# Low query parts and mask of an attention stage on 32x32 pieces of the array

**Profile.** The page is one execution under the profiler, slowest core; times in us unless marked ns, Lnnn a source line. Parts: engine busy times, 40 slices in busy tenths (PEclk is TensorE's granted clock), DMA queues, the critical chain, the costliest instruction groups (busy, mean ns, idle before and its releaser), DMA issues. The chain is left out here.

```text
span 2887.8 us, 81829 instructions
## 1 busy us (share of the span) xinstructions
PE 2732.6 (95%) x34480; PEld 1829.3 (63%) x34480; DVE 2041.3 (71%) x2970; ACT 1968.8 (68%) x2648; POOL 64.2 (2%) x105
## 2 busy tenths in 40 slices
PE   4979999997899959999999999999999999999989
PEld 2558888886444436666666666666666666666644
DVE  5544343433333259999999999999999999999954
ACT  3632222222433259999999999999999999999941
POOL 0000000001000010000000000000000000000000
PEclk9989999998899979999999999999999999999989
DMA  4046666674532294374374374373374373344354
GB/s 135 0 157 228 229 214 239 213 245 156 158 122 91 88 225 112 102 169 105 97 175 100 96 174 102 96 174 101 98 173 101 101 170 100 104 109 102 94 200 155
DMA packets 155162, 404.87 MB, mean 140 GB/s; under 512 B 49056, under 2 KB 90016, under 8 KB 130272
## 3 DMA queue, kind: packets, MB, share of 16 engines
q1 hardware_dynamic: 141824, 352.97, 41.7%
q0 software_dynamic: 13024, 47.45, 6.9%
HBM read 316.41 MB, written 83.95 MB: 139 GB/s over the span
## 5 line engine op out<-in xcount | busy, mean ns | idle before, releaser
L1724 DVE TENSOR_TENSOR at_plo<-at_e,at_phi 128x1024 f16<-128x1024 f32 x1024 | 1254.7, 1225 | 109.2 <-ACT at_phi L1700 79.5
L1697 ACT ACTIVATE at_e<-at_psS 128x1024 f32<-128x1024 f32 x1024 | 1061.8, 1037 | 115.3 <-PE at_psS L1661 114.8
L1677 PE MATMUL at_psO<-at_v,at_phi 128*128 128x129 f16 x8192 | 785.3, 221 | 1.8 <-issue 1.1
L1679 PE MATMUL at_psO<-at_v,at_plo 128*128 128x65 f16 x8192 | 771.7, 193 | 1.5 <-issue 1.3
L1677 PEld LDWEIGHTS at_psO<-at_v,at_phi 128*128 128x128 f16 x8192 | 726.8, 97 | 72.3 <-issue 18.3
L1679 PEld LDWEIGHTS at_psO<-at_v,at_plo 128*128 128x128 f16 x8192 | 721.7, 98 | 54.7 <-issue 1.8
L1700 ACT ACTIVATE at_phi<-at_psS 128x640 f16<-128x640 f32 x1024 | 738.7, 721 | 0.0
L1661 PE MATMUL at_psS<-at_qa,at_ks 128*128 128x512 f16 x2048 | 532.1, 383 | 1.1 <-issue 1.1
L585 PE MATMUL ga_psO<-l_emx,ga_colsT 128*128 128x260 f16 x4096 | 459.0, 273 | 0.0
L1648 PE MATMUL at_psS<-at_qb,at_ks 64*64 64x512 f16 x2048 | 405.5, 389 | 30.6 <-DMA at_kd<-k_high 28.9
L585 PEld LDWEIGHTS ga_psO<-l_emx,ga_colsT 128*128 128x128 bf16 x4096 | 394.1, 97 | 57.7
(11 more groups left out here) (115 smaller groups left out, 1428.3 us busy)
## 6 DMA issues: line engine op xcount, KB each, us to landing
at_v<-v_parts SPq DMA_DIRECT2D x64, 1032.0 KB, 5.5
ga_rows<-in_adj SPq DMA_DIRECT2D x32, 2048.0 KB, 9.2
mask_tiles<-ga_mask SPq DMA_DIRECT2D x32, 1024.0 KB, 11.0
at_mask<-mask_tiles POOLq DMA_DIRECT2D x64, 512.0 KB, 19.9
at_ks<-k_high SPq DMA_DIRECT2D x64, 512.0 KB, 5.4
at_ks<-k_low SPq DMA_DIRECT2D x64, 512.0 KB, 7.0
at_kd<-k_high SPq DMA_DIRECT2D x64, 256.0 KB, 7.5
v_parts<-qkv_v SPq DMA_DIRECT2D x64, 129.0 KB, 2.0
```

The source lines that it names most:

```text
L1677: nc.tensor.matmul(o_cols, phi[:, g % PB, qc], v[:, k, kt * VC:(kt + 1) * VC], start=j == 0 and r == 0 and q % OB == 0, stop=False, skip_g ...
L1679: mm = nc.tensor.matmul(o_cols[:, 0:dh + 1], plo[:, g % PB, qc], v[:, k, kt * VC:kt * VC + dh + 1], start=False, stop=False, skip_group_ch ...
L1697: nc.scalar.activation(e[:, g % EB, :], psS[:, g % SLOTS, :], ACT.Exp, scale=scale / W_SCALE).then_inc(high_done, 1)
L1724: nc.vector.tensor_tensor(plo[:, g % PB, :], e[:, g % EB, :], phi[:, g % PB, :], ALU.subtract).then_inc(lo_done, 1)
```

**Old kernel.**

| | before |
|---|---|
| median of 3 runs | 2887.8 us |
| profiled execution: its own time, its span | 2889.38 us, 2887.8 us |
| TensorE busy over the span | 2732.6 us (95%) |
| VectorE busy | 2041.3 us (71%) |
| ScalarE busy | 1968.8 us (68%) |
| weight loads busy | 1829.3 us (63%) |
| mean granted clock of TensorE | 0.98 |
| matmuls | 34480 |

**Reference program.**

```python
h = jnp.maximum(_layernorm(x, axis=-1), 0.0)
q = jnp.einsum('nd,hdk->hnk', h, Wqs)
k = jnp.einsum('nd,hdk->hnk', h, Wks)
v = jnp.einsum('nd,hdk->hnk', h, Wvs)
scores = jnp.einsum('hqk,hmk->hqm', q, k) * kd ** (-0.5)
scores = scores + IDENTITY_BIAS * eye - MASK_VAL * (1.0 - adj)
att = jax.nn.softmax(scores, axis=-1)
x = x + jnp.einsum('hqm,hmk,hko->qo', att, v, Wo)
```

**Modification.** The small pieces become 32x32. The keys are cut into quarters, one for each group of 32 rows of the array; a pair of steps is done at once, so that the four quarters' scores go to four different PSUM banks. The contraction of 64 is done as two chunks of 32, the mask as a third pass; each pass has 16 matmuls. The low queries and the high keys are loaded once for each row group, and the mask is kept by key quarters. The order of the key tiles changes with it, for the values too. The whole-array matmuls and all that follows keep their shapes.

```diff
-    MC = 2
-    MJ = NJ // MC
-    ITEM_INC = 16 * 7
-    MASK_INC = 16 * 4
+    R = 4
+    B32 = P // R
+    CK = dh // B32
+    NQ = NT // R
+    QC = NQ * P
+    FIRST = [(0, NQ // 2), (NQ // 2, NQ)]
+    WHOLE = [(0, NQ)]
+    ITEM_INC = 16 * (4 + 2 * R)
+    MASK_INC = 16 * R * R
...
-        mask = s.sb("mask", [P, 2, 2, QS, HC], F16)
+        mask = s.sb("mask", [P, 2, R, QS, QC], F16)
...
-        kd = s.sb("kd", [P, 2, HC], F16)
+        k32 = s.sb("k32", [P, 2, CK, QC], F16)
...
-        qb = s.sb("qb", [P, 2, QB], F16)
+        q32 = s.sb("q32", [P, 2, CK, QB], F16)
...
-                parts = [(q[r:r + dh, k, :], of[hrows, qcols]) for q, of in ((qa, d.qhi), (qb, d.qlo)) for r in (0, dh)]
-                parts += [(ks[0:dh, k, :], d.khi[hrows, :]), (ks[dh:P, k, :], d.klo[hrows, :]), (kd[dh:P, k, :], d.khi[hrows, HC:N])]
+                parts = [(qa[r:r + dh, k, :], d.qhi[hrows, qcols]) for r in (0, dh)]
+                parts += [(ks[0:dh, k, :], d.khi[hrows, :]), (ks[dh:P, k, :], d.klo[hrows, :])]
+                for r in range(R):
+                    group = slice(r * B32, (r + 1) * B32)
+                    parts.append((q32[group, k], d.qlo[hrows, qcols].rearrange("(c p) n -> p c n", p=B32)))
+                    parts.append((k32[group, k], d.khi[hrows, r * QC:(r + 1) * QC].rearrange("(c p) n -> p c n", p=B32)))
...
-                for m in range(MC):
-                    cols = slice(m * MJ * P, (m + 1) * MJ * P)
-                    for r in range(2):
-                        for u in range(2):
-                            pool.dma_start(mask[r * dh:(r + 1) * dh, b % 2, u, :, cols],
...
+                for m, (n0, n1) in enumerate(WHOLE if b else FIRST):
+                    for r in range(R):
+                        group = slice(r * B32, (r + 1) * B32)
+                        for u in range(R):
+                            pool.dma_start(mask[group, b % 2, u, :, n0 * P:n1 * P],
...
-            def score_quarters(g):
+            def key_tile(j, half):
+                return half * NJ + (j % BURST) * NQ + j // BURST
+
+            def score_32(g):
                 it, j, k = place(g)
-                b = it // H
-                if g >= SLOTS:
-                    pe.wait_ge(exp_done, g - SLOTS + 1)
+                b, n = it // H, j // BURST
+                if g >= BURST:
+                    pe.wait_ge(exp_done, g + BURST - SLOTS)
...
-                for u in range(2):
-                    to = slice(u * dh, (u + 1) * dh)
-                    keys = slice(j * P + u * dh, j * P + (u + 1) * dh)
-                    for r, of in enumerate((ks, kd)):
-                        rows = slice(r * dh, (r + 1) * dh)
-                        nc.tensor.matmul(psS[to, g % SLOTS, r * QB:(r + 1) * QB], of[rows, k, keys], qb[rows, k, :],
-                                         start=True, stop=False, skip_group_check=True)
-                for u in range(2):
-                    to = slice(u * dh, (u + 1) * dh)
-                    for r in range(2):
-                        rows = slice(r * dh, (r + 1) * dh)
-                        nc.tensor.matmul(psS[to, g % SLOTS, r * QB:(r + 1) * QB].rearrange("p (q n) -> p q n", n=P), c.mask_ident[rows, rows],
-                                         mask[rows, b % 2, u, :, j * P:(j + 1) * P], start=False, stop=False, skip_group_check=True)
+                tiles = [(r, u, slice(r * B32, (r + 1) * B32), slice(u * B32, (u + 1) * B32)) for u in range(R) for r in range(R)]
+
+                def scores(r, to):
+                    half, x = divmod(r, BURST)
+                    return psS[to, (g + x) % SLOTS, half * QB:(half + 1) * QB]
+
+                for ch in range(CK):
+                    for r, u, rows, to in tiles:
+                        nc.tensor.matmul(scores(r, to), k32[rows, k, ch, n * P + u * B32:n * P + (u + 1) * B32], q32[rows, k, ch, :],
+                                         start=ch == 0, stop=False, skip_group_check=True)
+                for r, u, rows, to in tiles:
+                    nc.tensor.matmul(scores(r, to).rearrange("p (q n) -> p q n", n=P), c.mask_ident[rows, rows],
+                                     mask[rows, b % 2, u, :, n * P:(n + 1) * P], start=False, stop=False, skip_group_check=True)
...
             for g in range(0, S + LAG, BURST):
-                for x in range(g, min(g + BURST, S)):
-                    score_quarters(x)
+                if g < S:
+                    score_32(g)
```

More of the change, by code:

```diff
@@ L1542, in paired_attention @@
     NOB = QS // OB
-    MC = 2
-    MJ = NJ // MC
-    ITEM_INC = 16 * 7
-    MASK_INC = 16 * 4
-    assert S % BURST == 0 and LAG % BURST == 0 and LAG < NJ
+    R = 4
[7 more added lines that the diff above has]
+    MASK_INC = 16 * R * R
+    assert BURST == 2 and R == 2 * BURST and NJ == NQ * BURST and S % BURST == 0 and LAG % BURST == 0 and LAG < NJ
     with ExitStack() as ctx:
         s = Scope(nc, ctx, "at")
-        mask = s.sb("mask", [P, 2, 2, QS, HC], F16)
+        mask = s.sb("mask", [P, 2, R, QS, QC], F16)
         ks = s.sb("ks", [P, 2, N], F16)
-        kd = s.sb("kd", [P, 2, HC], F16)
+        k32 = s.sb("k32", [P, 2, CK, QC], F16)
         v = s.sb("v", [P, 2, NT * VC], F16)
         qa = s.sb("qa", [P, 2, QB], F16)
-        qb = s.sb("qb", [P, 2, QB], F16)
+        q32 = s.sb("q32", [P, 2, CK, QB], F16)
         e = s.sb("e", [P, EB, 2 * QB], F32)
@@ L1566, in paired_attention @@
         psO = s.ps("psO", [P, NOB, 512])
-        mask_in = [[s.sem(f"mask_in{k}{m}") for m in range(MC)] for k in range(2)]
+        first_mask_in = [s.sem(f"first_mask_in{m}") for m in range(len(FIRST))]
+        mask_in = [s.sem(f"mask_in{k}") for k in range(2)]
         item_in = [s.sem(f"item_in{k}") for k in range(2)]
@@ L1618, in _ @@
                     pool.wait_ge(scored, (b - 1) * H * NJ)
-                for m in range(MC):
-                    cols = slice(m * MJ * P, (m + 1) * MJ * P)
-                    for r in range(2):
-                        for u in range(2):
-                            pool.dma_start(mask[r * dh:(r + 1) * dh, b % 2, u, :, cols],
-                                           maskD[b * QS:(b + 1) * QS, u * dh:(u + 1) * dh, r * HC + m * MJ * P:r * HC + (m + 1) * MJ * P]
-                                           .rearrange("q p n -> p q n")).then_inc(mask_in[b % 2][m], 16)
+                for m, (n0, n1) in enumerate(WHOLE if b else FIRST):
[3 more added lines that the diff above has]
+                            pool.dma_start(mask[group, b % 2, u, :, n0 * P:n1 * P],
+                                           maskD[b * QS:(b + 1) * QS, u * B32:(u + 1) * B32, r * QC + n0 * P:r * QC + n1 * P]
+                                           .rearrange("q p n -> p q n")).then_inc(mask_in[b % 2] if b else first_mask_in[m], 16)
             spread_bad(nc, pool, bad, bad_ready, bad_spread)
@@ L1640, in score_quarters @@
                     pe.wait_ge(item_in[k], (it // 2 + 1) * ITEM_INC)
-                if j % MJ == 0 and it % H == 0:
-                    pe.wait_ge(mask_in[b % 2][j // MJ], (b // 2 + 1) * MASK_INC)
-                for u in range(2):
-                    to = slice(u * dh, (u + 1) * dh)
-                    keys = slice(j * P + u * dh, j * P + (u + 1) * dh)
-                    for r, of in enumerate((ks, kd)):
-                        rows = slice(r * dh, (r + 1) * dh)
-                        nc.tensor.matmul(psS[to, g % SLOTS, r * QB:(r + 1) * QB], of[rows, k, keys], qb[rows, k, :],
-                                         start=True, stop=False, skip_group_check=True)
@@ L1650, in score_quarters @@
-                for u in range(2):
-                    to = slice(u * dh, (u + 1) * dh)
-                    for r in range(2):
-                        rows = slice(r * dh, (r + 1) * dh)
-                        nc.tensor.matmul(psS[to, g % SLOTS, r * QB:(r + 1) * QB].rearrange("p (q n) -> p q n", n=P), c.mask_ident[rows, rows],
-                                         mask[rows, b % 2, u, :, j * P:(j + 1) * P], start=False, stop=False, skip_group_check=True)
+                if it % H == 0:
+                    if b == 0 and n in (0, NQ // 2):
+                        pe.wait_ge(first_mask_in[n // (NQ // 2)], MASK_INC)
+                    if b > 0 and n == 0:
+                        pe.wait_ge(mask_in[b % 2], (b + 1) // 2 * MASK_INC if b % 2 else b // 2 * MASK_INC)
@@ L1659, in score_whole @@
                 for r in range(2):
-                    kt = r * NJ + j
+                    kt = key_tile(j, r)
                     mm = nc.tensor.matmul(psS[:, g % SLOTS, r * QB:(r + 1) * QB], ks[:, k, kt * P:(kt + 1) * P], qa[:, k, :],
```

**After the run.** The kernel now needs 4.0% more time.

The changed kernel takes 3007.23 us (median of 4 runs, 2998.57 to 3011.12) against 2886.8 us before: a ratio of 1.0405, 95% interval 1.039 to 1.0421, slower by 120 us. The profiled execution took 3005.64 us, with a span of 3004.1 us.

A forecast was written before the change was run, and what follows sets the result against it. The prediction took TensorE to bound the attention stage, with ScalarE and VectorE close behind. It summed 2888 - 109 (fewer passes) + 32 (taking out sums) + 5 (loads at the start) = 2816 us, range 2772 to 2880.

The forecast's parts named there:

- That TensorE bounds the stage: Attention stage: TensorE is the limit, busy 299.01 of 300 us at full clock, ScalarE and VectorE close behind.
- Three passes of small pieces in place of four, 109 us: TensorE's small-piece passes in each pair of steps: one fewer saves 0.21 us in each of 512 pairs, 109 us.
- 32 us given back when the sums are taken out once per item: Attention items: take-out of sums, formerly absorbed, costs some 0.5 us in each of 64 items, 32 us, an estimate.
- 77 were forecast: Attention pairs: the 109 us saved by fewer passes, less the 32 us for taking out sums.
- 5 us more at the stage's start: Start of the attention stage: more and smaller loads may add 5 us.
- the sum: Whole kernel: 2888 - 109 + 32 + 5 = 2816 us.
- the way named to a slower end: Small-piece passes: issue at 10 ns each makes a pass 0.32 us, kernel about 2929 us; slower had chance 0.18.

**Why the prediction was wrong.**

The cause of the slowdown is TensorE's instruction supply. A pair of steps went from 104 to 168 matmul and weight-load instructions. They come in packets of 16.4 KB, 256 instructions, through the same DMA engines as the stage's data. With pairs of some 3.25 and 3.35 us, TensorE uses up a packet every 5.0 us instead of every 8.2 us (256 / 168 x 3.25, 256 / 104 x 3.35). Where masks, keys and values are loaded together, packets came 9 to 10 us apart (at 1746.80, 1756.50 and 1765.81 us in one such stretch). The kernel before, whose packets came 8 to 9 us apart in such a stretch, stood for only 0.5 us at a time there; the new rate can't live on that. TensorE stopped in the midst of a run of matmuls, where a packet was used up, for up to 5.4 us: 106.0 us in the whole attention stage, where the kernel before has 4.8. Between 1100 and 2800 us each of the 53 stops ended 2.2 to 3.1 us after the next packet began to move. After a stop of 4 us the granted clock was 0.50; over the stage TensorE was busy for 95.9 us at this lower level (11.1 us before), which at half the rate lost some 48 us, an estimate.

This was shown from both sides. The kernel before with its matmuls merely cut into more pieces, the same loads and no 32x32 pieces, took 3042.21 us, with 70.8 us of such waits; some 43 us of its loss are no waits but pairs that last longer. The changed kernel without the stage's loads, with every instruction kept, took 2854.34 us, 1.1% faster than the kernel before (which was not run without its loads).

Point by point, where a quiet pair is a pair of steps without a stop, its length the median of the changed kernel without the stage's loads:

- That TensorE bounds the stage: right. It was busy 1596.63 of 1600 us before.
- Three passes of small pieces in place of four, 109 us: right in kind, too large. The passes shrank as said, about 0.22 us each. But the last one, with the step to the whole array, takes 0.41 us where it took 0.32, so the small pieces last 0.85 instead of 0.99 us. At 0.14 us over 512 pairs the gain is 70 us.
- 32 us given back when the sums are taken out once per item, because the loop through ScalarE and the score slots then closes too late: the mechanism was there, sized too large. A quiet pair lasts 3.21 to 3.23 us, and the one with the take-out 3.52: 0.3 us in 64 items, 20 us. In seven of eight pairs the stricter wait for slots is met in time: the pair starts 0.09 to 0.12 us after the end of the exponential that it waits for (1.7 to 2.0 us before the change). After the take-out the next pair starts 0.05 us behind that exponential, and 0.2 us late.
- Together these give 512 quiet pairs 1667 us, against 1718 us for the kernel before (3.35 to 3.36 us a pair): a gain of 51 us, where 77 were forecast.
- 5 us more at the stage's start: the first exponential came at 1046.8 us in place of 1041.5, but by luck. The wait for the first keys grew from 28.9 to 30.8 us, 2 us; the rest lies ahead of it, and the changed kernel with the same loads at the start and without later copies had its first exponential at 1042.9.
- The step that failed: the sum has no term for bringing the added instructions to TensorE; it puts that at nothing without a reason. Only the way named to a slower end gave them a price, as issue time in each pass (0.32 us at 10 ns an instruction, 2929 us), and passes took no such time. The price came from transferring the instructions against the loads: the stage took 1827.4 us, 160 us above its quiet pairs, of which the 106.0 us of stops and the 48 us of clock are 154. In the kernel before it took 1723.0, 5 us above them.

That is 104 of the 116 us between the two profiled executions; the start has 5 more, and behind the stage TensorE's wait for the last rows of the attention grew by 8 us (12.7 to 20.5), which was not looked into.

The added loads make the shortage worse. Without the copies for the row groups the changed kernel took 2956.47 us, 51 us less. Of these, 30 us are instruction waits (76.2 in place of 106.0 us), and by the same estimate some 7 us the clock; TensorE did not wait for these copies themselves after the first keys. With the unchanged matmuls all these loads, and those that the change drops, cost 59 us in another way: the kernel took 2945.29 us with next to no instruction waits, and TensorE waited for data. Spreading the loads out over the item was not tried.

**What to carry to other kernels.**

Count a change's instructions as data to be moved: divide the instructions of a packet by those of a pair of steps (or whatever repeats), and compare the time for which a packet lasts with the spacing at which packets come through in the stretch with the heaviest loads. Here the kernel before was already at the edge (8.2 us against 8 to 9), and short stops a packet apart showed it. Cutting matmuls into more pieces can lose there what the array gains. "issue" before a matmul, in lumps of microseconds, a multiple of a packet's instructions apart and always as long after a packet of the instruction queue, is its sign in a profile; no semaphore wait shows it.

**What the runs showed of the hardware that was not expected.**

- An instruction queue that uses 0.9% of the DMA engines' time can stop TensorE for up to 5.4 us at a time, when other queues keep the engines full (1.01 busy share from 1745 to 1771 us).
- The 53 stops from 1100 to 2800 us end 2.2 to 3.1 us after an instruction packet began to move. Where stops follow each other directly they lie 128 matmuls and 128 weight loads apart, and otherwise a multiple of that or one to three matmuls fewer.
- Passes of sixteen 32x32 pieces run at the pace of passes of four 64x64 pieces: two low passes take 0.45 us, as two passes did before. Only the last pass with the step to the whole array is dearer, 0.41 us in place of 0.32; why was not tested.
